# Projection input loaded a second time with tokens along columns, and weights stored as blocks

## The diff under test

The host hands x over a second time, with tokens along columns, as 40 blocks of 128 features by 4x512 tokens, and all weights as blocks of 128x2048 that are contiguous. The row form of x is read for the statistics only. Mean and reciprocal deviation of a chunk are spread along columns by two small transposes per tile; each block is normalised in place (subtract on GpSimd, for the first two blocks on VectorE; multiply on VectorE) and split into high and low parts. V is spilled so that a head is contiguous per partition. 64 absolute sums run in the projection stage, from its group 33 on, and 128 in attention (in five of six steps, before in two of three), with two loads ahead.

```diff
+    d_xT = dram("x_cols", [40, 128, 2048], F32, "ExternalInput")
+    d_wq = dram("wq", [16, 128, 2048], F32, "ExternalInput")
+    d_wk = dram("wk", [4, 128, 2048], F32, "ExternalInput")
+    d_wv = dram("wv", [4, 128, 2048], F32, "ExternalInput")
+    d_wo = dram("wo", [16, 128, 2048], F32, "ExternalInput")
+    d_wg = dram("wg", [64, 128, 2048], F32, "ExternalInput")
+    d_wu = dram("wu", [64, 128, 2048], F32, "ExternalInput")
+    d_wd = dram("wd_blocks", [64, 128, 2048], F32, "ExternalInput")
...
-    d_v = [dram(f"v_spill{x}", [T, KVH * HD], BF16, "Internal") for x in "hl"]
+    d_v = [dram(f"v_spill{x}", [KVH, 128, T // 128, HD], BF16, "Internal") for x in "hl"]
...
+    abs_src = [d[i] for d in (d_wg, d_wu, d_wd) for i in range(64)]
+    ABS_N = len(abs_src)
...
-    def abs_sum(a, buf):
+    def abs_sum(a, buf, end):
         sl = buf[:, (a % 2) * 2048:(a % 2 + 1) * 2048]
         SE.wait_ge(abs_in[a % 2], 16 * (a // 2 + 1))
         SE.activation(sl, sl, AF.Abs, accum_out=wacc[:, a:a + 1]).then_inc(abs_done, 1)
-    ABS_P = 96
+        if a + 2 < end:
+            SE.wait_ge(abs_done, a + 1)
+            abs_load(a + 2, buf)
+    ABS_P = 64
...
+        for t in range(4):
+            tiles_in[first_group[ci - 1] + t * n // 16].append(4 * ci + t)
+            blocks_in[first_group[ci - 1] + (3 + t) * n // 8].append(4 * ci + t)
...
+        x_sb = sb(st, "x_sb", [128, DM], F32)
+        xt = sb(st, "xt", [128, 2 * 2048], F32)
...
-        og = [sb(st, f"og{x}", [128, 3 * 512], BF16) for x in "hl"]
-        ab = sb(st, "ab", [128, 2 * 2048], F32)
...
+                if j < 4:
+                    SY.dma_start(out=x_first[:, j * DM:(j + 1) * DM],
+                                 in_=tile_rows(j)).then_inc(xf_in[j], 16)
+                    return
+                for e in (2 * j, 2 * j + 1):
+                    if e >= 10:
+                        SY.wait_ge(x_free, e - 9)
+                    SY.dma_start(out=x_sb[:, (e % 2) * 1024:(e % 2 + 1) * 1024],
+                                 in_=tile_rows(j)[:, (e % 2) * 1024:(e % 2 + 1) * 1024]
+                                 ).then_inc(x_in[e % 2], 16)
+            def load_t(n):
+                if n >= 2:
+                    SY.wait_ge(y_lo, n - 1)
+                SY.dma_start(out=xt[:, (n % 2) * 2048:(n % 2 + 1) * 2048],
+                             in_=d_xT[n]).then_inc(t_in[n % 2], 16)
...
+            load_t(0)
+            load_t(1)
+            load_w(0)
+            for j in tiles_in[0]:
+                load_x(j)
+            load_w(1)
+            load_t(2)
+            load_t(3)
...
                 if g + 1 < NG:
                     for j in tiles_in[g + 1]:
                         load_x(j)
+                    for n in blocks_in[g + 1]:
+                        load_t(n)
...
-            def turn(q):
-                j, qd = divmod(q, 4)
-                TE.wait_ge(ln_y, j + 1)
-                if q >= 4:
-                    TE.wait_ge(t_lo, q - 3)
-                for k in range(4):
-                    c = (j % 2) * DM + (qd * 4 + k) * 128
-                    t = TE.transpose(tb[q % 4][:, k * 128:(k + 1) * 128], x_sb[:, c:c + 128],
-                                     identf_s[:, :])
-                t.then_inc(t_done, 1)
-                if qd == 3:
-                    TE.wait_ge(t_done, q + 1)
-                    TE.nop().then_inc(x_free, 1)
+            def spread(j):
+                ci, t = divmod(j, 4)
+                TE.wait_ge(ln_rst, j + 1)
+                if t == 0 and ci >= 2:
+                    TE.wait_ge(m_copied, ci - 1)
+                    TE.wait_ge(y_mul, 4 * (ci - 1))
+                c = slice(t * 128, (t + 1) * 128)
+                TE.transpose(mb[ci % 2][:, c], bn2[:, 2 * j:2 * j + 1].to_broadcast([128, 128]),
+                             identf_s[:, :])
+                TE.transpose(rb[ci % 2][:, c], rst[:, j:j + 1].to_broadcast([128, 128]),
+                             identf_s[:, :]).then_inc(m_turned, 1)
...
+                    if gi == 0 and k % 4 == 0:
+                        TE.wait_ge(y_lo, 4 * ci + k // 4 + 1)
...
-                for q in quads_in[g]:
-                    turn(q)
+                if g >= 1:
+                    for j in tiles_in[g - 1]:
+                        spread(j)
...
+            def mean_copy(ci):
+                SE.wait_ge(m_turned, 4 * (ci + 1))
+                if ci >= 1:
+                    SE.wait_ge(y_sub, 4 * ci)
+                SE.copy(mean_b[:, :], mb[ci % 2][:, :]).then_inc(m_copied, 1)
...
+                for n in blocks_in[g]:
+                    if n % 4 == 0:
+                        mean_copy(n // 4)
+                if g == abs_first:
+                    SE.wait_ge(w_lo, len(items))
+                    abs_load(0, wf)
+                    abs_load(1, wf)
+                if g > abs_first and abs_next < ABS_P:
+                    abs_sum(abs_next, wf, ABS_P)
+                    abs_next += 1
+                for n in blocks_in[g]:
+                    block_hi(n)
                 SE.wait_ge(g_done, g + 1)
-                if g >= 3:
-                    SE.wait_ge(o_st[g % 3], 32 * (g // 3))
-                SE.copy(og[0][:, (g % 3) * 512:(g % 3 + 1) * 512],
+                if g >= 2:
+                    SE.wait_ge(o_st[g % 2], 32 * (g // 2))
+                SE.copy(og[0][:, (g % 2) * 512:(g % 2 + 1) * 512],
                         pb[g % 4][:, :]).then_inc(p_hi, 1)
-                for q in quads_in[g]:
-                    quad_hi(q)
+                if g > abs_first and g >= NG - 4 and abs_next < ABS_P:
+                    abs_sum(abs_next, wf, ABS_P)
+                    abs_next += 1
+            assert abs_next == ABS_P
...
+            def stats(j):
+                c = 24 * (j % 2)
+                for e in (2 * j, 2 * j + 1):
+                    if j < 4:
+                        VE.wait_ge(xf_in[j], 16)
+                        x = x_first[:, j * DM:(j + 1) * DM]
+                    else:
+                        VE.wait_ge(x_in[e % 2], 16 * (e // 2 - 3))
+                        x = x_sb[:, :]
+                    for k in (2 * (e % 2), 2 * (e % 2) + 1):
+                        t = VE.bn_stats(bn6[:, c + 6 * k:c + 6 * (k + 1)],
+                                        x[:, 512 * k:512 * (k + 1)])
+                    if j >= 4:
+                        t.then_inc(x_free, 1)
                 VE.drain()
-                VE.bn_aggr(bn2[:, 2 * c:2 * c + 2], bn6[:, 24 * c:24 * (c + 1)]).then_inc(ln_var, 1)
+                VE.bn_aggr(bn2[:, 2 * j:2 * j + 2], bn6[:, c:c + 24]).then_inc(ln_var, 1)
                 VE.wait_ge(ln_std, j + 1)
-                VE.reciprocal(rst[:, c:c + 1], std[:, c:c + 1])
-                VE.drain()
-                VE.tensor_scalar(x, x, bn2[:, 2 * c:2 * c + 1], rst[:, c:c + 1],
-                                 op0=OP.subtract, op1=OP.mult).then_inc(ln_y, 1)
-            def quad_lo(q):
-                VE.wait_ge(t_hi, q + 1)
-                VE.tensor_tensor(quad_dst(q, 1), quad_src(q), quad_dst(q, 0),
-                                 op=OP.subtract).then_inc(t_lo, 1)
+                VE.reciprocal(rst[:, j:j + 1], std[:, j:j + 1]).then_inc(ln_rst, 1)
+            def block_sub(n):
+                VE.wait_ge(t_in[n % 2], 16)
+                if n == 0:
+                    VE.wait_ge(m_copied, 1)
+                x = by_token(block_src(n))
+                VE.tensor_tensor(x, x, mean_b[:, :].unsqueeze(1).to_broadcast([128, 4, 512]),
+                                 op=OP.subtract).then_inc(y_sub, 1)
+            def block_mul(n):
+                ci = n // 4
+                VE.wait_ge(y_sub, n + 1)
+                if n % 4 == 0:
+                    VE.wait_ge(m_turned, 4 * (ci + 1))
+                x = by_token(block_src(n))
+                VE.tensor_tensor(x, x, rb[ci % 2][:, :].unsqueeze(1).to_broadcast([128, 4, 512]),
+                                 op=OP.mult).then_inc(y_mul, 1)
+            def block_lo(n):
+                VE.wait_ge(y_hi, n + 1)
+                VE.tensor_tensor(block_dst(n, 1), block_src(n), block_dst(n, 0),
+                                 op=OP.subtract).then_inc(y_lo, 1)
...
+            block_sub(0)
+            block_mul(0)
+            block_sub(1)
+            block_mul(1)
+            block_lo(0)
+            weight_lo(0)
+            block_lo(1)
+            block_mul(2)
+            block_lo(2)
+            block_mul(3)
+            block_lo(3)
...
+        def gpsimd():
+            for n in range(2, 4 * NCI):
+                ci = n // 4
+                GP.wait_ge(t_in[n % 2], 16 * (n // 2 + 1))
+                if n % 4 == 0 or n == 2:
+                    GP.wait_ge(m_copied, ci + 1)
+                if n == 2:
+                    GP.wait_ge(y_sub, 2)
+                x = by_token(block_src(n))
+                GP.tensor_tensor(x, x, mean_b[:, :].unsqueeze(1).to_broadcast([128, 4, 512]),
```

(184 more changed lines are left out.)

## The program it belongs to

```python
x = x + attn(layernorm(x)) @ wo          # causal, softmax over 4096 keys
def qlinear(x, w):                        # used for gate, up and down
    ws = mean(abs(w)) + 1e-5;             wq = clip(round(w / ws), -1, 1)
    xs = max(abs(x), -1) / 127 + 1e-5;    xq = clip(round(x / xs), -128, 127)
    return (xq @ wq.T) * xs * ws
y = layernorm(x)
x = x + qlinear(silu(qlinear(y, w_gate)) * qlinear(y, w_up), w_down)
```

## Where the time went without the edit

| | |
|---|---|
| median of 3 runs | 4097.88 us (4093.72 to 4098.66) |
| profiled execution | 4101.71 us, span of the slowest core 4100.2 us |
| spans of the cores | 4072.2 to 4100.2 us |
| busy share of the span | PE 93%, DVE 55%, ACT 48%, POOL 3% |
| moved by DMA | 691.82 MB, mean 169 GB/s |
| chain that ended last | PE 79%, DMA 6%, DVE 5%, ACT 3%, issue 3% |

### Its profile

One profiled execution on the slowest core, in us unless ns is written; L12 is line 12 of the kernel. 1 busy time (PEld: TensorE's weight loads), 2 busy tenths in 40 slices (PEclk: granted clock), 3 DMA queues, 4 the chain that ended last, 5 costly groups with the idle time before them and its releaser, 6 DMA issues.

```text
span 4100.2 us, 57119 instructions; the slowest of 8 cores (4072.2 to 4100.2 us)
## 1 busy us (share of the span) xinstructions
PE 3822.6 (93%) x19098; PEld 1918.4 (47%) x19098; DVE 2256.8 (55%) x3327; ACT 1953.3 (48%) x3018; POOL 133.3 (3%) x101
## 2 busy tenths in 40 slices
PE   6889999999959999999999699999999999878999
PEld 3344444444425565555655344444444444323444
DVE  5444333333207777777777246556666666597332
ACT  3444333233227898889989213334444444312221
POOL 0000000000000000000000000000000000043000
PEclk8999999999979999999999899999999999989999
DMA  6878544444464334353332556636667666587564
GB/s 183 239 236 235 172 162 155 160 166 155 144 188 114 113 129 140 111 150 121 110 118 73 175 193 187 184 102 190 191 191 193 190 188 191 181 267 246 179 193 134
DMA packets 378445, 691.82 MB, mean 169 GB/s; under 512 B 84016, under 2 KB 190768, under 8 KB 346416
## 3 DMA queue, kind: packets, MB, share of 16 engines
q1 hardware_dynamic: 341296, 453.27, 37.0%
q10 hardware_dynamic: 36864, 234.90, 17.3%
HBM read 604.21 MB, written 83.89 MB: 168 GB/s over the span
## 4 chain that ended last, share of the span: by engine, by line
PE 79%; DMA 6%; DVE 5%; ACT 3%; issue 3%; DVEq 2%; SPq 1%; ACTq 0%; POOL 0%; POOLq 0%; PEldq 0%
PE fb L951 22%; PE fb L1293 6%; PE tp L519 6%; PE pb L275 4%; PE pb L276 4%; PE pb L277 4%; PE pb L280 3%; PE pb L282 3%; PE pb L281 3%; PE sp L507 3%; PE sp L508 2%; PE sp L509 2%; PE op L539 2%; PE op L538 2%; PE op L537 2%
## 5 line engine op out<-in xcount | busy, mean ns | idle before, releaser
L991 ACT ACTIVATE sg<-wf,wsml 128x2048 bf16<-128x2048 f32 x192 | 382.5, 1993 | 393.3 <-DVE wd L1062 133.8
L579 DVE TENSOR_TENSOR ptl<-tp,pth 128x512 bf16<-128x512 f32 x576 | 397.6, 690 | 233.3 <-ACT pth L626 227.2
L951 PE MATMUL fb<-xqt,wgq 128*128 128x512 bf16 x2048 | 464.4, 380 | 0.4 <-ACT xqt L1006 0.4
L951 PE MATMUL fb<-xqt,wuq 128*128 128x512 bf16 x2048 | 462.9, 379 | 0.0
L618 ACT ACTIVATE s_ring<-s_ring,nb 128x512 f32<-128x512 f32 x576 | 417.3, 725 | 0.0
L385 DVE TENSOR_TENSOR ogl<-pb,ogh 128x512 bf16<-128x512 f32 x96 | 66.4, 692 | 619.4 <-ACT ogh L338 619.2
L106 ACT ACTIVATE ab<-ab 128x2048 f32<-128x2048 f32 x192 | 367.6, 1915 | 48.7 <-DMA ab<-wuT 31.8
L626 ACT CAST pth<-tp 128x512 bf16<-128x512 f32 x576 | 333.3, 579 | 104.8 <-PE tp L519 103.6
L519 PE MATMUL tp<-identf_s,s_ring 128*128 128x128 f32 x2304 | 348.6, 274 | 25.7 <-DVE ptl L579 25.1
L519 PEld LDWEIGHTS tp<-identf_s,s_ring 128*128 128x128 f32 x2304 | 278.2, 141 | 162.6 <-issue 75.5
L573 DVE TENSOR_SCALAR_CACHE_REDUCE s_ring<-sp,cm 128x512 f32<-128x512 f32 x448 | 332.4, 746 | 11.1 <-PE sp L509 7.2
(11 more groups left out here) (157 smaller groups left out, 6578.8 us busy)
## 6 DMA issues: line engine op xcount, KB each, us to landing
ab<-wgT ACTq DMA_DIRECT2D x64, 1024.0 KB, 6.2
ab<-wuT ACTq DMA_DIRECT2D x64, 1024.0 KB, 5.2
ab<-wdT ACTq DMA_DIRECT2D x64, 1024.0 KB, 5.3
wf<-wgT SPq DMA_DIRECT2D x64, 1024.0 KB, 6.5
wf<-wuT SPq DMA_DIRECT2D x64, 1024.0 KB, 6.7
wf<-wdT SPq DMA_DIRECT2D x64, 1024.0 KB, 6.5
wf<-wq SPq DMA_DIRECT2D x32, 1024.0 KB, 9.4
x_sb<-x_kv SPq DMA_DIRECT2D x32, 1024.0 KB, 7.8
```

The lines of the kernel that those rows point to most:

```text
L579: VE.tensor_tensor(pt[1][:, c], tp[e % 2][:, :], pt[0][:, c], op=OP.subtract).then_inc(a_lo, 1)
L951: t = TE.matmul(out, w[:, k * 512 + it * 128:k * 512 + (it + 1) * 128], xt[:, k * 512:(k + 1) * 512], start=(k == 0), stop=(k == KCH - 1))
L991: SE.activation(sg3[:, (e % 2) * 2048:(e % 2 + 1) * 2048], slot_ap(m), AF.Sign, bias=half, scale=1.0).then_inc(it_act, 1)
```

## Timing with the edit

New time over old: 1.0267, so slower.

The changed kernel is slower: it took 4198.67 and 4213.53 us where the kernel before took 4093.72 to 4098.66 us, ratio 1.0267 (95% interval 1.0221 to 1.0313). The profiled execution took 4198.67 us, that of the kernel before 4101.71 us. Runs in which a whole die was granted a lower clock are left out, but in the two that are kept some cores were still granted about 0.8 of TensorE's clock for part of the projection, which lengthens the slowest core beyond what the change itself costs. So stages are compared on core 0, whose mean clock was nearly the same in both profiles (0.974 and 0.973).

The account below looks back on a forecast made before the run. The prediction took TensorE to bound the projection. Its terms, -118 (projection), -19 (start of attention), +26 (attention) and -3 (later stages), sum to -114 us; with part held back for unseen stalls it forecast 3995 us, range 3950 to 4045.

Parts of the forecast that it names:

- the prediction's sum of -114 us: Whole kernel: projection -118, start of attention -19, attention +26, later stages -3 us.
- the later stages: After attention: larger pieces are read but loads were little waited for, minus 3 us.
- 26 us for attention: Attention: 32 more absolute sums on ScalarE, mostly hidden, plus 16 us in the last steps and plus 10 earlier.
- 10 us for the sums: Attention before its last steps: the added sums, mostly hidden in ScalarE's idle time, cost plus 10 us.
- 16 us for the last steps: End of attention: about eight sums fall where ScalarE was busy 46.77 of 50 us, plus 16 us.
- instead of 118: Projection: with the transposes off TensorE it ends near 1057 instead of 1175 us, minus 118.
- 95 groups of 10.1 us: Projection after group 0: the remaining groups run at TensorE's matmul pace, 963 us.
- 15 us of stalls: Projection: stalls where key and value weights double the loads, 15 us.
- the 9 us for the small transposes: Projection: 80 small transposes that spread the statistics stay on TensorE, an estimated 9 us.
- 70 for group 0: Start of the projection: it gets no better, and group 0 ends at 70 us.
- The wait for V: Start of attention: V read in long rows, wait 30 us instead of 49.3, minus 19.
- The strongest way to a slower result: Attention waits for ScalarE (110 us), block loading and GpSimd's subtract eat the projection's gain: about 4125 us; chance of slower 0.04.

## Afterwards

### Why the prediction was wrong

On core 0 the prediction's sum of -114 us became +14. Of the 128 us between them 85 are a projection that gained less than forecast, and 49 are an attention that lost more; the start of attention and the later stages make up the other -6.

**The main cause of the slower time: ScalarE waits for its own sums, which makes attention longer.** On every core the exponentials take 72 to 78 us longer. The new pace of the sums alone, put on the kernel before, gave the same: 1092 to 1094 us from first to last exponential, instead of 1016 to 1019. With the wait taken out of the changed kernel's attention (each load issued ahead of a sum again) and the same 128 sums it was 1030 to 1037 us, and the kernel took 0.9946 of the time of the one before. The prediction charged 26 us for attention: 32 more sums mostly hidden in ScalarE's idle time (10), and 16 in the last steps. That term was mis-sized, because it counted the sums and not the wait that the diff puts behind each: `SE.wait_ge(abs_done, a + 1)` directly after sum a. ScalarE, core 0 after, one sum (start us, duration, then idle and what ended it):

```profile
1801.80 1.92 ACT L104 ACTIVATE ab<-ab 128x2048 f32<-128x2048 f32 x1
1803.61 0.19 ACT L104 ACTIVATION_READ_ACCUMULATOR ab<-ab 128x1 f32 x1
1803.88 0.33 ACTq L98 DMA_DIRECT2D ab<-wd_blocks  x1
1804.32 0.72 ACT L691 ACTIVATE s_ring<-s_ring,nb 128x512 f32<-128x512 f32 x1 [0.51 <-ACT ab L104]
```

Before, core 0, the wait was for the sum of an earlier step, long done, and the load went out ahead of the sum, beside a cast:

```profile
1799.82 0.59 ACT L626 CAST pth<-tp 128x512 bf16<-128x512 f32 x1 [0.43 <-PE tp L519]
1799.89 0.34 ACTq L100 DMA_DIRECT2D ab<-wdT  x1
1800.33 1.91 ACT L106 ACTIVATE ab<-ab 128x2048 f32<-128x2048 f32 x1
1802.15 0.19 ACT L106 ACTIVATION_READ_ACCUMULATOR ab<-ab 128x1 f32 x1
1802.24 0.71 ACT L618 ACTIVATE s_ring<-s_ring,nb 128x512 f32<-128x512 f32 x1
```

From the start of a sum to the next exponential it takes 2.52 us instead of 1.91. Most of the gap of 0.51 us is the issue of the load, 0.33 us, which ran beside a cast before and now stands alone; 0.08 us pass ahead of it and 0.10 behind it. The gaps are 62.0 us over attention on core 0, on top of 61 us of new sums (32 of 1.9 us). Together that is 123 us. Against it stood, from 1200 to 2200 us, 97.4 us of idle time before the casts and 24.4 us before sums, nearly all of it for late loads; but 60.2 us of the first kind are still there after the change, so much of it was no room for more work. The steps show how the two combine: 7.16 us before; 7.24 with 128 sums and no wait; 7.42 with 96 sums and the wait; 7.64 with both. Each alone costs 0.08 and 0.26, together 0.48. Times 144 steps, that is 12, 37 and 69 us. So the prediction's 10 us for the sums was about right for sums without a wait. Its 16 us for the last steps was too much: from step 140 to the last exponential it took 24 us instead of 19 on core 0. The second load ahead ended the late loads on core 0, but it wasn't needed: without the wait and with one load ahead they cost 5.4 us.

**The projection gave 33 us instead of 118 on core 0.** On another chip, over cores at full clock, the new projection ended in the mean 19 us earlier than the old one (1145 to 1166 us against 1169 to 1180). The prediction took TensorE as the limit once its transposes were gone: 95 groups of 10.1 us and 15 us of stalls. The early groups did gain a little (group 15 ends at 243 instead of 258 us on core 0; in the mean of the other chip's cores 248 instead of 254), but a chunk of keys and values takes 91 to 93 us on core 0, where it took 92.3 before, though the transposes are gone. The step that failed is to price the new loads and block work as hidden. The chunks of keys and values took 717 us on core 0 (425 to 1143), where the prediction's terms give about 655 (64 groups of 10.1 us and most of the 9 us for the small transposes): some 60 of the missing 85 us. There this work forms a loop through in-order queues. Core 0 after, SyncE's issues:

```profile
697.87 0.36 SPq L224 DMA_DIRECT2D v_spillh<-ogh  x1
...
698.87 10.04 SPq L193 DMA_DIRECT2D x_sb<-x_kv  x4
...
715.47 9.46 SPq L193 DMA_DIRECT2D x_sb<-x_kv  x4
...
736.51 0.60 SPq L200 DMA_DIRECT2D xt<-x_cols  x1
```

and VectorE beside it, from the first block of one chunk to the first of the next:

```profile
657.85 2.29 DVE L411 TENSOR_TENSOR xt<-xt,rb 128x2048 f32<-128x2048 f32 x1 [11.85 <-POOL xt L460]
662.28 5.05 DVE L416 TENSOR_TENSOR lntl<-xt,lnth 128x2048 bf16<-128x2048 f32 x1 [2.14 <-ACT lnth L331]
...
690.53 2.29 DVE L411 TENSOR_TENSOR xt<-xt,rb 128x2048 f32<-128x2048 f32 x1 [3.88 <-POOL xt L460]
694.91 2.29 DVE L416 TENSOR_TENSOR lntl<-xt,lnth 128x2048 bf16<-128x2048 f32 x1 [2.09 <-ACT lnth L331]
697.12 0.68 DVE L448 TENSOR_TENSOR ogl<-pb,ogh 128x512 bf16<-128x512 f32 x1
...
705.96 2.55 DVE L388 BATCH_NORM_STATS2 bn<-x_sb 128x6 f32<-128x512 f32 x4 [6.83 <-DMA x_sb<-x_kv]
...
731.82 0.16 DVE L395 RECIPROCAL rst<-std 128x1 f32<-128x1 f32 x1 [0.49 <-ACT std L317]
...
751.47 2.29 DVE L411 TENSOR_TENSOR xt<-xt,rb 128x2048 f32<-128x2048 f32 x1 [12.87 <-POOL xt L460]
```

The fourth block holds up the low part of a group (697.12), the store of that group waits for it, and only behind that store does SyncE issue the row tiles (698.87), which VectorE gets at 705.96. With two half-tile buffers the four statistics last until 732. Then come the next store and behind it the first block's load (736.5), its landing and GpSimd's subtract, and the first multiply at 751.5. In order: 39 us of blocks, 9 to the first statistics, 26 of statistics, 5 to the block's load, 15 to the first multiply, together the 94 us from one first multiply to the next in this chunk. TensorE stands behind it in its own order: it idled 5.13 us once in this chunk before a spread transpose, and from 716.1 us, within that gap, to 722.9 it was granted half its clock (1.2 GHz), so that matmuls came 0.43 us apart instead of 0.22. With the first row tile and the first two blocks loaded earlier the chunk takes 83.8 us and TensorE is busy throughout (100.00 us of 100): that the order of these loads set the period is shown.

The other 24 us or so lie in the chunks of queries, whose last group ends at 425 us on core 0, where the prediction's own terms (70 for group 0, 31 groups of 10.1, 15 of stalls) give about 400. There TensorE waited 30.0 us in 13 times for the split of query weights, and ScalarE 94.8 us for their loads. No run changed that, so its cause stays open.

**What was right.** The wait for V fell by 17 us on core 0 (forecast 19, with the start of attention 17 us shorter). Over the eight cores it fell by 3 to 17 us, in the mean 10, so the match on core 0 is partly luck, and no run changed V's layout alone. The strongest way to a slower result was named: ScalarE becomes what attention waits for (110 us), and the block loading stalls every chunk and eats the gain. Both happened, at 75 and about 85 us; its price was 4125 us, and 4152 to 4159 us were measured where the clock was little lowered. Its chance of 0.04 was far too small.

**What stays open.** Most of the rest of the 2.67% goes with the clock of about 0.8. On core 4, the slowest, the projection ended at 1215 us, 72 us after core 0, and the whole span is 83 us longer. Rows of cores 2 to 5 show 0.79 to 0.87 from 110 to 440 us, while TensorE was busy, as here on core 4, after:

```profile
110.00:220.00 110.00, 105.25 (x389) 43.74 (x398) 53.96 (x35) 37.04 (x29) 18.09 (x4) 0.79 0.55 191
```

The same projection, with the wait taken out of attention, ran without it (4085.70 to 4093.06 us, all cores 0.970 or more), so it doesn't have to come with the change; whether the change makes it likelier was not settled.

### What to carry to other kernels

A wait of an engine for its own instruction just issued is not free, even if nobody else is involved: here it cost 0.61 us a sum, most of it because the issue of a load lost its cover. Issue the load one step later, behind a wait that is long satisfied. Before moving work onto an engine, add up its whole time per step (busy, own waits, gaps between dependent instructions) and compare it with the step, because idle time between dependent instructions is not all room. And before taking work off the engine that limits, close the loop of the others through their in-order queues (load, statistics, blocks, store): if its sum is near the period, the period stays, as here with 94 us in the chunk shown against 92.3 before.

### What the runs showed of the hardware

ScalarE stood still for 0.51 us each time between its own sum and the next exponential (62.0 us in 119 times). From the end of the sum's last record to the issue of the load that waited for the sum, 0.08 us passed. The Trainium skill, "Perfetto Trace Analysis", section "DVE / Act Engine Instruction", says that the update of a semaphore has to propagate after the engine has finished before anyone sees it. The trace agrees, with those 0.08 us; the rest of the 0.51 is the issue (0.33 us) and 0.10 us behind it.

The split of a block on VectorE, with both inputs in SBUF, took 5.05 us instead of 2.29 where GpSimd's subtract was under way. GpSimd, core 0 after:

```profile
653.17 4.50 POOL L460 TENSOR_TENSOR xt<-xt,mean_b 128x2048 f32<-128x2048 f32 x1 [56.80 <-DMA xt<-x_cols]
660.65 4.54 POOL L460 TENSOR_TENSOR xt<-xt,mean_b 128x2048 f32<-128x2048 f32 x1 [2.97 <-DMA xt<-x_cols]
```

The split starts at 662.28 and ends at 667.33, 2.14 us after GpSimd's end at 665.19, so nearly the whole of its 2.29 us lies behind GpSimd's instruction. Ten splits of this core took 3.56 to 6.56 us, and all ten began inside a subtract of GpSimd and ended 2.14 to 2.16 us after it. Multiplies that overlapped a subtract, with one of their inputs in PSUM, took 2.29 us as ever. The Trainium skill, "SBUF — State Buffer", section "SBUF: two separate sides", says that the pair of ports shared by the two engines is an exclusive lock, which an instruction of VectorE with two SBUF inputs also needs, and that the loser waits for the whole instruction; the trace agrees.
